# Output projection of an attention and mixture-of-experts kernel: from two fp32 products to six fp32r products of high and low parts

**Profile.** One profiled execution on the slowest core, in us unless ns is written; L12 is line 12 of the kernel. 1 busy time (PEld: TensorE's weight loads), 2 busy tenths in 40 slices (PEclk: granted clock), 3 DMA queues, 4 the chain that ended last, 5 costly groups with the idle time before them and its releaser, 6 DMA issues.

```text
span 857.3 us, 17924 instructions
## 1 busy us (share of the span) xinstructions
PE 794.2 (93%) x5880; PEld 725.2 (85%) x5881; DVE 486.1 (57%) x1350; ACT 368.1 (43%) x790; POOL 330.3 (39%) x357
## 2 busy tenths in 40 slices
PE   5999999986379999999999999999999999999993
PEld 4766666653279999998999999899999999999993
DVE  4667777766854456445544744464474465444442
ACT  3444444524344355334434533353363354433441
POOL 1222655555632343226224432532344332443441
PEclk9999999996589999999999999999999999999998
DMA  8501222232664236224532722362263312232231
GB/s 357 188 2 44 94 94 94 92 115 88 208 210 86 50 65 180 41 60 97 143 62 38 189 53 46 78 176 44 59 183 49 62 35 49 38 52 50 38 52 20
DMA packets 42915, 78.87 MB, mean 92 GB/s; under 512 B 6770, under 2 KB 26810, under 8 KB 42626
## 3 DMA queue, kind: packets, MB, share of 16 engines
q0 software_dynamic: 17664, 26.66, 16.6%
q1 hardware_dynamic: 18308, 32.97, 11.9%
q10 hardware_dynamic: 6912, 18.88, 7.3%
HBM read 54.96 MB, written 24.31 MB: 92 GB/s over the span
## 4 chain that ended last, share of the span: by engine, by line
PE 81%; DVE 6%; issue 4%; ACT 3%; POOL 2%; DMA 1%; DVEq 0%; SPq 0%; ACTq 0%; POOLq 0%
PE ps L575 42%; PE ps L588 21%; PE ps L533 4%; PE ps L516 3%; PE ps L613 2%; POOL xg L1193 2%; PE ps L558 2%; PE ps L531 1%; PE ps L482 1%; ACT xn L663 1%; DVE st L841 1%; PE ps L629 1%; DVE stc L902 1%; DMA rows<-xg 1%; PE ps L458 1%
## 5 line engine op out<-in xcount | busy, mean ns | idle before, releaser
L575 PE MATMUL ps<-xhi,whi 128*128 128x256 f32 x1024 | 210.1, 287 | 7.7 <-issue 7.7
L575 PE MATMUL ps<-xlo,whi 128*128 128x256 f32 x1024 | 205.5, 282 | 0.0
L575 PE MATMUL ps<-xhi,wlo 128*128 128x256 f32 x1024 | 204.8, 281 | 0.0
L785 ACT ACTIVATE sg<-ps 128x256 f32<-128x256 f32 x256 | 98.2, 384 | 231.3 <-PE ps L575 221.8
L1103 DVE TENSOR_TENSOR hf<-ps,sg 128x256 f32<-128x256 f32 x256 | 108.3, 423 | 145.8 <-ACT sg L785 138.3
L575 PEld LDWEIGHTS ps<-xhi,whi 128*128 128x128 f32 x1024 | 157.6, 190 | 9.5 <-issue 9.2
L1095 DVE TENSOR_TENSOR hlo<-hf,hhi 128x256 fp32r<-128x256 f32 x256 | 108.7, 425 | 100.2 <-ACT hhi L772 100.2
L575 PEld LDWEIGHTS ps<-xlo,whi 128*128 128x128 f32 x1024 | 157.8, 189 | 0.0
L575 PEld LDWEIGHTS ps<-xhi,wlo 128*128 128x128 f32 x1024 | 157.5, 189 | 0.0
L772 ACT ACTIVATE hhi<-hf 128x256 fp32r<-128x256 f32 x256 | 106.8, 417 | 89.8 <-DVE hf L1103 88.9
L588 PE MATMUL ps<-whi,hlo 128*128 128x256 f32 x512 | 144.4, 282 | 0.0
(11 more groups left out here) (184 smaller groups left out, 925.2 us busy)
## 6 DMA issues: line engine op xcount, KB each, us to landing
raw<-we ACTq DMA_DIRECT2D x48, 384.0 KB, 4.0
rows<-xg SPq DMA_DIRECT2D x36, 256.0 KB, 2.8
raw<-we SPq DMA_DIRECT2D x16, 384.0 KB, 5.6
out<-X SPq DMA_DIRECT2D x8, 512.0 KB, 4.5
modb<-modscr SPq DMA_DIRECT2D x8, 384.0 KB, 4.0
X<-x SPq DMA_DIRECT2D x1, 2560.0 KB, 17.6
xg<-padt SPq DMA_DIRECT2D x8, 266.0 KB, 3.1
X<-x SPq DMA_DIRECT2D x3, 512.0 KB, 11.0
```

The costliest lines, as they stand in the source:

```text
L575: mm = pe.matmul(ps[f % 4][:, o:o + BLK], a[:, at:at + P], b_[:, k, :], start=(k == 0 and a is hi and b_ is xhi), stop=(k == KH - 1 and b_ ...
L785: act.activation(sg[:, f % 2, :], ps[f % 4][:, 0:BLK], ACT.Silu).then_inc(sg_r, 1)
```

**Old kernel.**

| what | before |
|---|---|
| median of three runs | 859.44 us |
| profiled execution, its own time | 858.96 us |
| its span | 857.3 us |
| PE busy | 794.2 us (93%) |
| DVE busy | 486.1 us (57%) |
| ACT busy | 368.1 us (43%) |
| POOL busy | 330.3 us (39%) |
| the eight scatters of a step begin at (steps 2 to 6) | 90.88, 113.69, 136.79, 160.21, 183.05 us |
| step 4, PE: last k^T v product ends, projection begins and ends | 132.56, 133.37, 138.92 us |
| step 4, PE: one 128-row piece of the projection | 1.37 us (0.31 for the bias row, 1.06 for two fp32 products) |
| step 7, PE: projection begins and ends | 197.56, 207.54 us |
| fp32r products of 256 columns in the expert stage, one after another | begin at 242.02, 242.14, 242.26 us |
| chain of waits, share of the span | PE 81%, DVE 6%, issue 4%, ACT 3%, POOL 2% |

**Computes.**

```python
h = _layernorm(x) * (1 + ca) + sa
qkv = h @ Wqkv_w.T + Wqkv_b                 # 32 heads of 8 columns
ctx = einsum(einsum(q, k), v)               # no softmax: q (k^T v)
ctx = groupnorm(ctx) * gn_w + gn_b          # over a head's 8 columns and 512 rows
x = x + ga * (ctx @ out_w.T + out_b)        # the output projection
h = _layernorm(x) * (1 + cb) + sb
# each row: the 2 best of 8 experts; out += w_e * (silu(h@w1.T) * (h@w3.T)) @ w2.T
x = x + gb * ffn(h)
```

**Patch.** The high part of a number is its value rounded to fp32r, the low part is what is left. The projection becomes high times high, high times low and low times high. ScalarE writes the high parts (gTh, owgh), VectorE subtracts for gTl, GpSimd subtracts for owgl. The products go to PSUM banks 0 and 1, so the wait for the sums into X moves ahead of the transposes that fill those banks. The order of the steps on ScalarE and GpSimd changes too.

```diff
@@ memory, shared with wlo0, which is filled later
+            gTh = sb("gTh", [P, KH, S], F32R, stack=late)
+            gTl = sb("gTl", [P, KH, S], F32R, stack=late)
+            owgh = sb("owgh", [P, KH, D], F32R, stack=late)
+            owgl = sb("owgl", [P, KH, D], F32R, stack=late)
@@ TensorE
                 if nxt:
                     pe.wait_ge(xn_r, i + 2)
+                    wait(pe, x1_r, i * 2)
...
                 if cur:
                     pe.wait_ge(qT_r, i * 2 + 2)
-                    wait(pe, x1_r, i * 2)
...
-                def project(n):
-                    for j in (2 * n, 2 * n + 1):
-                        o = ps[2 + n][:, j % 2 * D:(j % 2 + 1) * D]
-                        pe.matmul(o, both[:, :], gao[:, bass.ds(i, 1), :], start=True, stop=False)
+                def high_sums(j):
+                    o = ps[j // 2][:, j % 2 * D:(j % 2 + 1) * D]
+                    pe.matmul(o, both[:, :], gao[:, bass.ds(i, 1), :], start=True, stop=False)
+                    for w in (owgh, owgl):
                         for k in range(KH):
-                            mm = pe.matmul(o, gT[:, k, j * P:(j + 1) * P], owg[:, k, :], start=False, stop=(k == KH - 1))
-                    mm.then_inc(o_ps, 1)
+                            pe.matmul(o, gTh[:, k, j * P:(j + 1) * P], w[:, k, :], start=False, stop=False)
+
+                def low_sums(j):
+                    for k in range(KH):
+                        if j == 0:
+                            pe.wait_ge(gTl_r, i * 2 + k + 1)
+                        mm = pe.matmul(ps[j // 2][:, j % 2 * D:(j % 2 + 1) * D], gTl[:, k, j * P:(j + 1) * P],
+                                       owgh[:, k, :], start=False, stop=(k == KH - 1))
+                    return mm
 
                 if cur:
-                    pe.wait_ge(gT_r, i * 2 + 2)
-                    pe.wait_ge(owg_r, i + 1)
...
-                    project(0)
-                    project(1)
+                    pe.wait_ge(owl_r, i + 1)
+                    pe.wait_ge(gTh_r, i * 2 + 2)
+                    high_sums(0)
+                    high_sums(2)
+                    low_sums(0)
+                    low_sums(2)
+                    for j in (1, 3):
+                        high_sums(j)
+                        low_sums(j).then_inc(o_ps, 1)
@@ ScalarE, in a step
+                if cur:
+                    act.wait_ge(owg_r, i + 1)
+                    act.activation(owgh[:, :, :], owg[:, :, :], ACT.Copy).then_inc(owh_r, 1)
                 if old and nxt:
                     exponents(i - 2)
                 if prv:
                     if nxt:
                         wait(act, scat, 16 + (i - 2) * 128)
                         second_norm(i - 1, q)
+                if cur:
+                    act.wait_ge(gn_r, i + 1)
+                    for dst, ready in ((gTh, gTh_r), (gT, gT_r)):
+                        for h in range(KH):
+                            act.activation(dst[:, h, :], ps[2 + h][:, :], ACT.Identity, bias=gns[:, 1, h:h + 1],
+                                           scale=gns[:, 0, h:h + 1]).then_inc(ready, 1)
                 if cur and nx2:
                     first_norm(i + 2)
...
-                if cur:
-                    act.wait_ge(gn_r, i + 1)
-                    for h in range(KH):
-                        act.activation(gT[:, h, :], ps[2 + h][:, :], ACT.Identity, bias=gns[:, 1, h:h + 1],
-                                       scale=gns[:, 0, h:h + 1]).then_inc(gT_r, 1)
                 if last and i == B - 1:
@@ VectorE, in a step, between the two modulations of h and ahead of the mask
+                if cur:
+                    for h_ in range(KH):
+                        dve.wait_ge(gT_r, i * 2 + h_ + 1)
+                        dve.tensor_tensor(gTl[:, h_, :], gT[:, h_, :], gTh[:, h_, :].bitcast(F32), ALU.subtract).then_inc(gTl_r, 1)
                 if nxt:
                     dve.wait_ge(ktv_ps, i + 2)
...
-                        dve.tensor_tensor(xb(i, n * 2 * D, 2 * D), ps[2 + n][:, :], xb(i, n * 2 * D, 2 * D), ALU.add)\
+                        dve.tensor_tensor(xb(i, n * 2 * D, 2 * D), ps[n][:, :], xb(i, n * 2 * D, 2 * D), ALU.add)\
@@ GpSimd, in a step
                 if cur:
-                    group_norm(i)
-
                     hold(pool, mb_ld, i * 16 + 16)
+                    hold(pool, o_ps, i * 2)
                     pool.tensor_tensor(owg[:, :, :], ow, modb[q][:, 0:1, :].broadcast_to([P, KH, D]), ALU.mult)\
                         .then_inc(owg_r, 1)
+                    hold(pool, owh_r, i + 1)
+                    pool.tensor_tensor(owgl[:, :, :], owg[:, :, :], owgh[:, :, :].bitcast(F32), ALU.subtract).then_inc(owl_r, 1)
+                    group_norm(i)
```

More of the change, by code:

```diff
@@ L130, in adaln_moe_kernel @@
         whi = [sb("whi0", [P, NCH * WC], F32R), None]
+        with ExitStack() as late:
+            chunk0 = sb("chunk0", [P, WC], stack=late)
+            gTh = sb("gTh", [P, KH, S], F32R, stack=late)
+            gTl = sb("gTl", [P, KH, S], F32R, stack=late)
+            owgh = sb("owgh", [P, KH, D], F32R, stack=late)
+            owgl = sb("owgl", [P, KH, D], F32R, stack=late)
         wlo = [sb("wlo0", [P, NCH * WC], F32R), None]
@@ L242, in adaln_moe_kernel @@
             sem(n) for n in ("t1_ps", "hT_r", "q_ps", "qT_r", "kv_ps", "kv_r", "ktv_ps", "bd_r"))
-        c_ps, cs_l, cs_r, g_ps, g_cp, gn_l, gn_r, gT_r, owg_r = (
-            sem(n) for n in ("c_ps", "cs_l", "cs_r", "g_ps", "g_cp", "gn_l", "gn_r", "gT_r", "owg_r"))
+        c_ps, cs_l, cs_r, g_ps, g_cp, gn_l, gn_r, gTh_r, gT_r, gTl_r, owg_r, owh_r, owl_r = (
+            sem(n) for n in ("c_ps", "cs_l", "cs_r", "g_ps", "g_cp", "gn_l", "gn_r", "gTh_r", "gT_r", "gTl_r", "owg_r", "owh_r", "owl_r"))
         gv_l, gv_r = sem("gv_l"), sem("gv_r")
```

**Forecast.** TensorE bounds the attention steps before, with GpSimd nearly full; after the change a chain on GpSimd bounds them from step 2. 859.4 + 9 (scatters of step 6, start-up included) + 4 (step 7) = 872 us, range 863 to 879.

**After the run.** The edit cost 2.4% of the run time.

| what | before | after |
|---|---|---|
| median, 4 runs each | 859.88 us | 879.62 us (877.77 to 883.38) |
| ratio to before, 95% interval | | 1.0236 [1.0206, 1.0266] |
| span of the profiled execution | 857.3 us | 875.7 us |
| first scatters (step 2) begin | 90.88 | 93.30 |
| mean distance of the scatters, steps 2 to 6 | 23.04 | 26.49 |

The last row says where to look: the expert stage is as long as before, and all of the 18.4 us between the two spans is lost ahead of it. The loss is made of 2.4 us up to the first scatters, 13.8 us in the four distances between the scatters of steps 2 to 6, and 2.5 us from there to the second block of expert rows (71.6 us before, 74.1 after); the sum of 18.7 and the spans differ by the 0.3 us of the last row.

What follows compares the result with a forecast made beforehand.

Steps and rivals of the forecast that it cites:

- Direction and loop: Attention steps from step 2: a chain closes on GpSimd, 26.1 us a cycle instead of 22.8 to 23.4; slower, chance 0.90.
- the start-up: Steps 0 and 1, without scatters: TensorE gains 1.4 us each, so the first scatters begin about 2.2 us earlier.
- The gain per piece of the projection: Projection on TensorE: a piece falls from 1.37 us to about 1.0, so 1.5 us a step.
- The four distances: Four periods of GpSimd's cycle at 26.1 us, less 0.8: step 6 scatters begin at about 192.3 instead of 183.05.
- the narrower roots: Roots on GpSimd: being narrower, they take 0.8 us off the total over the four periods.
- Step 7: Last attention step: low products begin some 7 us after the high ones; X is ready 4 us later.
- The expert stage stays as it is: Expert stage after attention: unchanged, adding nothing to the sum.
- The strongest way to the other side: Attention: unseen slack keeps steps TensorE-bound; 1.4 us in each of seven steps gives 850 us; faster by over 0.3%: 0.06.

**Why the prediction was right in its direction and missed its range.**

The main cause of the slowdown: the high and low parts of the weights are made by a relay (GpSimd owg 1.29 us, ScalarE owgh with its handovers 0.84, GpSimd owgl 1.29) that the change puts ahead of the group norm, into a loop over GpSimd (scatters, roots, group norm, contexts, routing, scatters) that already had 10.3 us of scatters in each step and in which GpSimd had only 0.3 to 1.3 us of waiting ahead of the group norm. With the high and low weights made once and used for all batches, owg behind the group norm again and all other work of the change kept, the attention stage was 20.1 us shorter than in the changed kernel and 1.4 us shorter than before the change. The change itself lost 18.7 us there, and 19.7 us by the medians (859.9 to 879.6). The forecast was 872 us, at most 879.

- **Direction and loop: right.** The prediction said that GpSimd, nearly full, closes a chain from one batch's scatters to the next, and that the distance grows from 23 to 26.1 us. Measured: 26.5 on average, with 3.1 us more from roots to group norm and 0.5 us more from there to the scatters. Moving owgl alone behind the group norm gave back 9.7 us (869.9 us).
- **The term that failed: the start-up.** The prediction let the first scatters begin 2.2 us earlier, from 1.4 us gained by TensorE in each of steps 0 and 1. They began 2.4 us later (93.30 instead of 90.88), a miss of 4.6 us, and the largest one. Two parts of it were wrong, of nearly the same size.
  - The gain per piece of the projection. The prediction took 0.31 + 6 x 0.12 = 1.0 us, with the price of a product from the middle of the expert stage. Measured: 1.22 us, against 1.37 before. Six products behind the bias row take 0.91 us. Four pieces give 0.6 us in a step, not 1.5. That is also what the later distances show with the relay away: 22.4 instead of 23.0. At the start-up even this did not arrive. With the relay in step 0 alone the first scatters began at 91.00 us, 0.1 us later than before, not 2.2 earlier.
  - The hold between GpSimd and VectorE was not in the sum: a VectorE operation on SBUF tiles that begins beside one of GpSimd's ends only with it. In step 0 a copy of VectorE took 0.80 us beside owg instead of 0.17, the projection began 0.6 us later behind the roots (10.83 instead of 10.23), and the step was as long as before (21.3 us from roots to roots). TensorE also waits 0.88 us there for the last sum into X, which now reads the bank that the next transposes fill. In step 1 an operation of 0.16 us took 1.08 us (the rows below, before and after), and the step lasted 22.14 us instead of 21.42. With owg alone put ahead of the group norm from step 1 on, the first scatters came at 93.24 instead of 91.00; 0.6 us of that lies ahead of step 0's roots, where the two kernels do not differ, 0.9 in step 1 and 0.7 in step 2.

```profile
56.95 0.16 DVE L909 TENSOR_TENSOR chst<-msq,mvc 128x2 f32<-128x2 f32 x1
```

```profile
56.93 1.27 POOL L1230 TENSOR_TENSOR owg<-A,modb 128x512 f32<-128x512 f32 x1
57.14 1.08 DVE L931 TENSOR_TENSOR chst<-msq,mvc 128x2 f32<-128x2 f32 x1
```

  A piece of the projection in step 0, after; the next piece begins at 47.23:

```profile
46.02 0.38 PE L536 MATMUL ps<-gao,both 2*128 2x256 f32 x1
46.32 0.51 PE L539 MATMUL ps<-owgh,gTh 128*128 128x256 f32 x2
46.66 0.40 PE L539 MATMUL ps<-owgl,gTh 128*128 128x256 f32 x2
46.90 0.40 PE L545 MATMUL ps<-owgh,gTl 128*128 128x256 f32 x2
```

- **The four distances: sized 2.4 us too small** (four times 26.1 less 0.8 for the narrower roots, 103.6, against 106.0 measured). VectorE's part of the group norm comes 0.5 and 0.6 us late (steps 4 and 6) or one of GpSimd's own small operations is stretched (1.13 us instead of 0.19, in steps 3 and 5): the hold again.
- **Step 7: right on the engine, 1.5 us too large for the end.** The prediction had the low products wait and X ready 4 us later. X came at 28.6 us after the scatters of step 6 began, against 24.5 before, 4 us as said; 1.6 us of it were made up before the second expert block, so 2.5 us remained.
- **The expert stage stays as it is: right** (602.7 and 602.4 us from the second block on).
- **The strongest way to the other side**, steps bound by TensorE and a gain of 1.4 us in each, was not what happened. With the relay away TensorE is busy nearly throughout again (88.0 of the 89.7 us of the four distances), but the gain is 0.6 us a step, and GpSimd's loop has no wait ahead of the group norm either.

What stays open: how the 20.1 us divide. In the order of the runs, owg ahead of the group norm costs 8.8 us at the second expert block (0.6 of it ahead of step 0's roots, and most of the rest owg's own 1.29 us in places without a wait), owgh and a covered owgl 3.6, and owgl ahead of the group norm with its wait 7.7, but no run has taken the hold between the two engines away and left the work, so its share in each is not known. Nor was a version run that keeps all work and gains.

**What to carry to other kernels.**

Price a change by the loops that it lengthens, not by the engine that it relieves: here 0.6 us a step saved on TensorE met 3.4 us put into the loop over GpSimd. Where two loops have nearly the same length, moving an operation from one to the other gained nothing (889 us with gTl behind the routing). Work has to land where both have slack, in the kernel as it is after the change and not as it was before, and every input of that place has to be there already: with the weights made one step ahead it took 900 us, since GpSimd waited 10.8 us for gate rows. Before a GpSimd operation is placed, look at what VectorE does at that time: a small operation between two SBUF tiles that takes 0.18 us alone took 1.29 beside owg.

**What the runs showed of the hardware that had not been expected.**

- GpSimd and VectorE hold each other up, and the one that begins second is the one held: a 0.18 us operation of VectorE took 1.29 us beside owg, and in step 3 of the changed kernel a 0.19 us operation of GpSimd, begun 0.14 us into a modulation by VectorE, took 1.13 us and ended with it. A sum of VectorE with one input in PSUM was not lengthened. In the kernel before it begins inside owg and keeps its 0.69 us:

```profile
129.36 1.29 POOL L1205 TENSOR_TENSOR owg<-A,modb 128x512 f32<-128x512 f32 x1
...
130.43 0.69 DVE L913 TENSOR_TENSOR kv<-ps,A 128x512 f32<-128x512 f32 x1 [0.30 <-PE ps L516]
```

  A modulation, with two inputs in SBUF, that began 0.54 us into owg (128.61 us, in the run that made the high and low weights once) took 1.82 us instead of 1.22.
- The granted clock of TensorE fell to its lower level in, or up to 2 us behind, waits of 3.83 and 3.26 us in the changed kernel, 1.86 us with owg alone ahead of the group norm, and, with owgl behind the group norm, 1.75 and 1.13 us. A wait of 1.70 us in step 4 of the changed kernel left it at the full clock, so the length of the last wait does not tell by itself. Seven to ten microseconds then ran at half pace: the projection of step 3 of the changed kernel took 8.4 us, against 4.9 in step 4.
- Small fp32r products do not reach the price of a long row of them: 0.12 us each in the expert stage, 0.15 us each in groups of six behind a bias row.
